# Cross attention with one scores product: exponentials and row sums per head, probabilities normalised on GpSimd and transposed on TensorE

### What does this kernel compute?

```python
    def _L2_xattn_ref(x, latents, shift, scale, ln1_w, ln1_b, ln2_w, ln2_b, Wq, Wkv, Wout):
        DIM = 128
        HEADS = 16
        DIM_HEAD = 64
        INNER = HEADS * DIM_HEAD
        ...
        b = x.shape[0]
        xn = layernorm(x, ln1_w, ln1_b)
        ln = layernorm(latents, ln2_w, ln2_b)
        q = ln @ Wq
        kv = xn @ Wkv
        k, v = jnp.split(kv, 2, axis=-1)
        ...
        q = q * (1.0 + scale[:, None, :, None]) + shift[:, None, :, None]
        attn_scale = DIM_HEAD ** (-0.5)
        qk = jnp.einsum('bihd,bjhd->bhij', q.astype(jnp.float32), k.astype(jnp.float32)) * attn_scale
        attn = jax.nn.softmax(qk, axis=-1).astype(v.dtype)
        out = jnp.einsum('bhij,bjhd->bihd', attn, v)
        out = out.reshape(b, -1, INNER)
        return out @ Wout
    ...
    x = x + _L1_ffn_ref(...)
    x = x + _L2_xattn_ref(ctx_1024, _layernorm(x, axis=-1), fside_Bx16_0, fside_Bx16_0, ...)
    x = x + _L2_ffn_ref(_layernorm(x, axis=-1), ...)
```

### Which lines change?

The scores are computed once, queries on the partitions. The attention scale moves into the scaling of the queries. ScalarE takes the exponentials straight from those banks, one head (128x128) at a time, with the head's negated maxima as bias and the row sums as a second output. VectorE takes reciprocals of the eight sums of a half; GpSimd multiplies the 128x1024 probabilities of a half with them; TensorE transposes them head by head; VectorE copies the transposed banks to SBUF for `weigh`. The products with ones, the turned scores, the split and the transpose of the maxima are gone. ScalarE copies the output instead of VectorE normalising it. The projections alternate between two banks, and the order of work on each engine is new.

```diff
-    ones = arena.take(DH)
-    nm = arena.take(2 * H)
-    nm2 = [arena.take(P, BF16) for _ in range(2)]
-    nmT = [arena.take(P, BF16) for _ in range(2)]
+    nm, total, share = (arena.take(2 * H) for _ in range(3))
+    probs = [arena.take(H * P) for _ in range(2)]
     pT = [[arena.take(GT) for _ in range(2)] for _ in range(2)]
-    rsum = arena.take(GT)
     aoT = arena.take(H * DH)
 
-    nat_bank, turned_bank = (bank[0], bank[6]), (bank[2], bank[3])
-    Q0, K0, Q1, K1, V0, V1 = range(6)
+    nat_bank, turned_bank, proj_bank = (bank[0], bank[6]), (bank[2], bank[3]), (bank[1], bank[5])
...
+        def turn_in(g, b):
+            p.wait_ge(vp.sem, vp.at(g, 2 * (b - GB + 1)))
+            nc.gpsimd.tensor_copy(cT[:, b % GB * P:(b % GB + 1) * P], cnT[:, ds((g * GB + b) * P, P)]).then_inc(ct.sem, 1)
+
+        def normalise(g, b, half):
+            p.wait_ge(inv.sem, inv.at(g, 2 * b + half + 1))
+            rows3 = probs[b % 2][:, half * 2 * GT:(half + 1) * 2 * GT].rearrange("p (h k) -> p h k", k=P)
+            at = b % 2 * H + half * 8
+            nc.gpsimd.tensor_tensor(rows3, rows3, share[:, at:at + 8].unsqueeze(2).to_broadcast([P, 8, P]),
+                                    ALU.mult).then_inc(norm.sem, 1)
+
+        def step(g, b):
+            normalise(g, b, 1)
+            if more(g, b + 2):
+                turn_in(g, b + 2)
+            if more(g, b + 1):
+                normalise(g, b + 1, 0)
+
...
-        def split_max(g, b, c):
-            n = nm[:, b % 2 * H:b % 2 * H + H]
-            v.wait_ge(nmt.sem, nmt.at(g, b - 1))
-            v.wait_ge(mx.sem, mx.at(g, 4 * b + 4))
-            ...
-
-        def normalise(g, b, half, c):
-            v.wait_ge(av.sem, av.at(g, 4 * b + 2 * half + 2))
-            c.link(nc.vector.reciprocal(rsum, bank[5]))
-            v.wait_ge(yd.sem, yd.at(g, b))
-            nc.vector.tensor_tensor(aoT[:, half * GT:(half + 1) * GT], bank[4], rsum, ALU.mult).then_inc(aon.sem, 1)
...
+        def invert(g, b, half):
+            v.wait_ge(ex.sem, ex.at(g, 2 * b + half + 1))
+            at = b % 2 * H + half * 8
+            nc.vector.reciprocal(share[:, at:at + 8], total[:, at:at + 8]).then_inc(inv.sem, 1)
+
+        def copy_turned(g, b, half):
+            for part in range(2):
+                v.wait_ge(tp.sem, tp.at(g, 4 * b + 2 * half + part + 1))
+                v.wait_ge(av.sem, av.at(g, 2 * (b - 1) + half + 1))
+                nc.vector.tensor_copy(pT[half][part], turned_bank[part]).then_inc(pc.sem, 1)
 
...
-        def step(g, b, c):
+        def step(g, b):
             if more(g, b + 1):
                 row_max(g, b + 1, 0)
-                scale_q(g, b + 1, 1)
+            invert(g, b, 1)
+            copy_turned(g, b, 0)
+            if more(g, b + 2):
+                scale_q(g, b + 2, 0)
             if b:
-                normalise(g, b - 1, 1, c)
+                update(g, b - 1)
+            if more(g, b + 1):
+                invert(g, b + 1, 0)
+            copy_turned(g, b, 1)
             if more(g, b + 1):
                 row_max(g, b + 1, 1)
-                split_max(g, b + 1, c)
-            if b:
-                update(g, b - 1)
             if more(g, b + 2):
-                scale_q(g, b + 2, 0)
-            normalise(g, b, 0, c)
-
...
         def natural(g, b, half):
             t.wait_ge(qd.sem, qd.at(g, 2 * b + 1 + half))
-            t.wait_ge(kvc.sem, kvc.at(g, 4 * b + 1 + half))
-            t.wait_ge(mx.sem, mx.at(g, 4 * b + 2 * half))
+            t.wait_ge(kc.sem, kc.at(g, 2 * b + 1 + half))
+            t.wait_ge(ex.sem, ex.at(g, 2 * b + half))
...
-        def turn_max(g, b):
-            ...
-
-        def turned_scores(g, b, half):
-            t.wait_ge(nmc.sem, nmc.at(g, b + 1))
-            t.wait_ge(ex.sem, ex.at(g, 4 * b + 2 * half))
+            ins.then_inc(nat.sem, 1)
+
+        def turn(g, b, half):
+            t.wait_ge(norm.sem, norm.at(g, 2 * b + half + 1))
+            for part in range(2):
+                t.wait_ge(pc.sem, pc.at(g, 4 * b + 2 * half + part - 1))
+                for i in range(4):
+                    ins = nc.tensor.transpose(turned_bank[part][:, i * P:(i + 1) * P],
+                                              probs_of(b, half, part)[:, i * P:(i + 1) * P], core.ident)
+                ins.then_inc(tp.sem, 1)
+
...
+        def project_v(g, b, half, queries):
+            if queries:
+                t.wait_ge(*((kc.sem, kc.at(g, 2 * queries)) if half else (qd.sem, qd.at(g, 2 * queries))))
             else:
...
+            t.wait_ge(ct.sem, ct.at(g, b + 1))
+            nc.tensor.matmul(proj_bank[half], cT[:, b % GB * P:(b % GB + 1) * P], wv[:, half * GT:(half + 1) * GT],
+                             start=True, stop=True).then_inc(vp.sem, 1)
 
         def weigh(g, b, half):
-            t.wait_ge(ex.sem, ex.at(g, 4 * b + 2 * half + 2))
-            t.wait_ge(kvc.sem, kvc.at(g, 4 * b + 4))
+            t.wait_ge(pc.sem, pc.at(g, 4 * b + 2 * half + 2))
+            t.wait_ge(vc.sem, vc.at(g, 2 * b + 2))
             t.wait_ge(aon.sem, aon.at(g, 2 * b + half))
             for i in range(4):
                 for part in range(2):
                     at = b % GB * H * DH + (2 * (half * 4 + i) + part) * DH
-                    nc.tensor.matmul(bank[4][rows(part), i * P:(i + 1) * P], v_rows[:, at:at + DH],
-                                     pT[half][part][:, i * P:(i + 1) * P], start=True, stop=True)
-            for part in range(2):
-                nc.tensor.matmul(bank[5][rows(part), :], ones, pT[half][part], start=True, stop=True).then_inc(av.sem, 1)
-
...
         def step(g, b):
-            turned_scores(g, b, 0)
             if more(g, b + 1):
                 natural(g, b + 1, 0)
-                project(g, b + 1, Q1)
+            turn(g, b, 0)
             if b:
-                weigh(g, b - 1, 1)
-            if more(g, b + 1):
-                project(g, b + 1, K1)
-            turned_scores(g, b, 1)
+                project_out(g, b - 1)
+            if more(g, b + 2):
+                project(g, b + 2, Q0, b + 1)
+                project(g, b + 2, K0, b + 1)
+            weigh(g, b, 0)
+            turn(g, b, 1)
             if more(g, b + 1):
                 natural(g, b + 1, 1)
-                project(g, b + 1, V0)
-            if b:
-                project_out(g, b - 1, 0)
+            if more(g, b + 2):
+                project(g, b + 2, Q1, b + 1)
+                project(g, b + 2, K1, b + 1)
+            weigh(g, b, 1)
             if more(g, b + 1):
-                project(g, b + 1, V1)
-            if b:
-                project_out(g, b - 1, 1)
-            if more(g, b + 2):
-                project(g, b + 2, Q0)
-            weigh(g, b, 0)
-            if more(g, b + 1):
-                turn_max(g, b + 1)
-            if more(g, b + 2):
-                project(g, b + 2, K0)
-
-        t.wait_ge(set_, 3)
-        for k in (Q0, K0, Q1, K1, V0, V1):
-            project(0, 0, k)
+                for half in range(2):
+                    project_v(g, b + 1, half, b + 3 if more(g, b + 2) else 0)
+
...
         def exps(g, b, half):
-            a.wait_ge(st.sem, st.at(g, 4 * b + 2 * half + 2))
-            a.wait_ge(av.sem, av.at(g, 4 * (b - 1) + 2 * half + 2))
+            a.wait_ge(mx.sem, mx.at(g, 2 * b + half + 1))
+            a.wait_ge(tp.sem, tp.at(g, 4 * (b - 2) + 2 * half + 2))
             for part in range(2):
-                nc.scalar.activation(pT[half][part], turned_bank[part], ACT.Exp, scale=SCALE).then_inc(ex.sem, 1)
+                cols = heads(b, half, part)
+                for i in range(4):
+                    ins = nc.scalar.activation(probs_of(b, half, part)[:, i * P:(i + 1) * P],
+                                               nat_bank[part][:, i * P:(i + 1) * P], ACT.Exp,
+                                               bias=nm[:, cols.start + i:cols.start + i + 1],
+                                               accum_out=total[:, cols.start + i:cols.start + i + 1])
+            ins.then_inc(ex.sem, 1)
+
+        def copy_out(g, b, half):
+            a.wait_ge(av.sem, av.at(g, 2 * b + half + 1))
+            a.wait_ge(yd.sem, yd.at(g, b))
+            nc.scalar.activation(aoT[:, half * GT:(half + 1) * GT], bank[4], ACT.Copy).then_inc(aon.sem, 1)
 
         def step(g, b):
-            exps(g, b, 0)
+            if b:
+                copy_out(g, b - 1, 1)
             if more(g, b + 1):
-                copy_k(g, b + 1, 1)
-            exps(g, b, 1)
+                exps(g, b + 1, 0)
+            if more(g, b + 2):
+                copy_k(g, b + 2, 0)
+            copy_out(g, b, 0)
+            if more(g, b + 1):
+                exps(g, b + 1, 1)
+            if more(g, b + 2):
+                copy_k(g, b + 2, 1)
             if more(g, b + 1):
                 copy_v(g, b + 1, 0)
                 copy_v(g, b + 1, 1)
-                copy_max(g, b + 1)
-            if more(g, b + 2):
-                copy_k(g, b + 2, 0)
 
```

(123 more changed lines are left out.)

48 lines of the change are left out of this document (24 added, 24 removed).

### What does the profiler show before the change?

How to read it: one execution, slowest core, us unless ns; L and a number is a source line. 1 busy time by engine, 2 the same in 40 slices (tenths; PEclk the granted TensorE clock), 3 DMA queues, 4 the chain that set the end, 5 groups by cost and what they waited for, 6 DMA issues and landing times.

```text
span 3382.4 us, 74104 instructions
## 1 busy us (share of the span) xinstructions
PE 2249.1 (66%) x25288; PEld 1811.8 (54%) x25289; DVE 1746.1 (52%) x4405; ACT 1092.1 (32%) x2141; POOL 961.6 (28%) x1140
## 2 busy tenths in 40 slices
PE   4988688888844864999999649532221456666660
PEld 3666487788832552777777536321111235655660
DVE  3565577777763336788888544444445222111125
ACT  2333276777731322222222113121111113323330
POOL 1111310000134352000000033234555515555551
PEclk9899698998957985999999759655555678777775
DMA  1000000000031121000000311200112222222215
GB/s 72 1 0 1 24 15 14 14 14 14 17 105 46 50 66 33 2 0 0 0 0 0 111 48 31 104 20 31 38 39 72 60 65 76 71 71 71 76 52 224
DMA packets 123058, 147.91 MB, mean 44 GB/s; under 512 B 27199, under 2 KB 103547, under 8 KB 121147
## 3 DMA queue, kind: packets, MB, share of 16 engines
q1 hardware_dynamic: 97779, 98.63, 10.0%
q0 software_dynamic: 25088, 46.59, 4.2%
HBM read 90.24 MB, written 59.36 MB: 44 GB/s over the span
## 4 chain that ended last, share of the span: by engine, by line
PE 40%; DVE 23%; issue 17%; another core or an unknown queue 8%; ACT 5%; SPq 2%; POOL 2%; DVEq 2%; DMA 1%; ACTq 0%; POOLq 0%
PE psum L2153 4%; DVE scratch L1274 3%; PE psum L2173 3%; PE psum L819 3%; PE psum L837 3%; PE psum L1374 2%; PE psum L2147 2%; PE psum L1368 2%; PE psum L1395 2%; ACT scratch L926 2%; PE psum L427 1%; DVE scratch L2492 1%; SPq L1950 1%; PE psum L2127 1%
## 5 line engine op out<-in xcount | busy, mean ns | idle before, releaser
L2469 DVE COPY scratch<-psum 88x512 f32<-88x512 f32 (+2 forms) x156 | 107.4, 688 | 568.6 <-remote 287.4
L2000 POOL DMA_INDIRECT m_sorted_x<-scratch x352 | 341.9, 971 | 127.9 <-issue 112.0
L926 ACT ACTIVATE scratch<-psum 128x1024 bf16<-128x1024 f32 x320 | 322.8, 1051 | 25.0 <-PE psum L819 24.1
L2023 POOL DMA_INDIRECT m_y<-xnT,scratch x224 | 220.2, 983 | 354.5 <-ACT xnT L2265 291.3
L2153 PE MATMUL psum<-scratch,xnT 128*128 x784 | 220.9, 436 | 125.9 <-issue 77.9
L819 PE MATMUL psum<-scratch 128*128 128x128 bf16 x2560 | 212.7, 230 | 64.9 <-ACT scratch L926 48.5
L2023 POOL DMA_INDIRECT m_y<-scratch x200 | 196.6, 983 | 176.9 <-ACT scratch L2265 121.7
L837 PE MATMUL psum<-scratch 128*128 128x32 bf16 x7680 | 245.7, 178 | 0.1
L2153 PEld LDWEIGHTS psum<-scratch,xnT 128*128 128x128 f32 x784 | 160.6, 244 | 155.9 <-issue 146.8
L837 PEld LDWEIGHTS psum<-scratch 128*128 128x128 bf16 x7680 | 231.4, 97 | 0.2 <-ACT scratch L926 0.2
L2173 PE MATMUL psum<-scratch 88*128 (+2 forms) x1248 | 190.0, 301 | 60.4 <-ACT scratch L2265 32.1
(11 more groups left out here) (350 smaller groups left out, 5236.4 us busy)
## 6 DMA issues: line engine op xcount, KB each, us to landing
scratch<-m_sorted_x SPq DMA_DIRECT2D x432, 65.0 KB, 1.8
scratch<-m_y SPq DMA_DIRECT2D x16, 1024.0 KB, 6.0
scratch<-in_m_up SPq DMA_DIRECT2D x1, 5808.0 KB
m_sorted_x<-scratch POOLq DMA_INDIRECT x352
m_sorted_x<-in_m_pad SPq DMA_DIRECT2D x83, 65.0 KB
scratch<-scratch SPq DMA_DIRECT2D x32, 168.0 KB, 2.5
scratch<-in_ctx SPq DMA_DIRECT2D x2, 2048.0 KB, 11.1
scratch<-m_y SPq DMA_DIRECT2D x16, 256.0 KB, 2.8
```

The source lines that it names most:

```text
L926: nc.scalar.activation(oh[n % 4], places_at[n % 2], ACT.Relu).then_inc(rla.sem, 1)
L2000: nc.gpsimd.indirect_dma_start(out=sorted_x, out_offset=bass.IndirectOffsetOnAxis(ap=index[i][:, n:n + 1], axis=0), in_=staged[i][:, n * R ...
L2023: nc.gpsimd.indirect_dma_start(out=y_rows, out_offset=bass.IndirectOffsetOnAxis(ap=y_index[q][:, i:i + 1], axis=0), in_=ys[q % RING][:, i ...
L2469: nc.vector.tensor_copy(hTs[u % 2][0:rows], bank[6 + u % 2][0:rows, :]).then_inc(hc.sem, 1)
```

### What were the times without the change?

| | |
|---|---|
| time, median of 3 runs | 3078.65 us (3078.62 to 3094.9) |
| span of the profiled execution | 3382.4 us |
| PE busy over the span | 2249.1 us (66%) |
| DVE busy | 1746.1 us (52%) |
| ACT busy | 1092.1 us (32%) |
| POOL busy | 961.6 us (28%) |
| L1274 DVE RECIPROCAL, 128x512 | 64 times 3357 ns |
| L1258 DVE TENSOR_REDUCE, row maxima of 128x512 | 128 times 680 ns |
| L1466 ACT exponentials, 128x512 | 128 times 595 ns |
| L332 POOL TENSOR_TENSOR, 128x512 f32 (another stage) | 32 times 1042 ns |
| L2469 DVE copy of a 128x512 f32 PSUM bank (another stage) | 40 times 692 ns |

### What did the forecast say?

TensorE bound the kernel before; afterwards a ring through the score banks, 8.1 + 1.05 + 1.3 + 3.2 + 0.6 + 1.0 + 0.2 = 15.45 us, would save 1.5 us times 32 = 48 us, giving 3031 us, range 2980 to 3078.

### What happened to the run time?

Run time went down by 3.1%.

The changed kernel took 2985.73 us (median of 4 runs, 2980.28 to 2992.32) against 3085.69 us for the kernel before (4 runs, 3078.62 to 3094.9): a ratio of 0.9685, 95% interval 0.9653 to 0.9718, and 100 us less.

What follows compares the result with a forecast made beforehand.

Steps and rivals of the forecast that it cites:

- TensorE is the bound: Attention stage before the change: TensorE limits it, busy 247.21 of 250 us at clock 1.00, with VectorE busy 201.58.
- TensorE's work falls to 14.1 us: TensorE per sequence: 4.7 us of products and about 0.2 of turning maxima go, sixteen f32 transposes add about 2.1.
- the new ring through scores, maxima, exponentials, K copy and second V projection: Expected next limit per sequence, a chain of waits through the single pair of score banks: 15.45 us.
- the work ahead of the second half's scores: First term of the 15.45 us: the second half's scores can start only about 8.1 us into the step.
- fill and drain about even out: Start and end of the stage: no net gain or loss counted beside the 48 us from the steps.
- neither VectorE nor GpSimd binds after the change: Per sequence, VectorE loses 6.7 us of reciprocals and gains 2.8 of bank copies, GpSimd gets about 4; neither limits.
- The way to the other side: Row sums on ScalarE cost a further 0.25 us per head, making 0.65; ring 17.5 us, TensorE loses clock, 3097 us.

### Why was the prediction right, and where it missed?

The forecast was 3031 us (2980 to 3078), a gain of 48 us; the gain was 100. Direction and range held, the range by 6 us; the size was half.

**The main cause.** Before the change one sequence (a step) took 16.94 us, and three limits lay close together: TensorE's work, 16.71 us (measured with the reciprocals replaced by copies, TensorE then busy all the time); the one PSUM bank that the Q, K and V projections share, so that each waits for the reader of the last, 16.48 us (measured with the reciprocals and the products with ones both gone); and VectorE with its 3.36 us reciprocals and its order of work, 16.09 us (measured with two banks and without those products). The change lifts all three at once, and that is why it gains. Fewer of the lifts bring less than half of it: with copies in place of the reciprocals alone the kernel took 3058.85 us, without the products with ones alone 3066.02 (before: 3079.13), with both 3044.73 (before: 3076.03), without the products and with a second bank but the reciprocals kept 3034.31 (before: 3080.33). All three, with the scores still computed twice, bring 2981.62 us against 3079.24 and a step of 14.92 us: 98 us, as much as the whole change. Computing the scores once cuts TensorE's work further, to 13.79 us, but a new ring (a closed chain of waits) through VectorE and ScalarE holds the step at 14.84. That this lies beside 14.92 is chance.

**Step: "TensorE is the bound".** True to a part: it was busy 247.21 of 250 us. But the forecast read this as the only limit, and without the products with ones, some 1.8 us of TensorE's work (16.71 less 14.92), the step fell by just 0.4. That it did no harm is because the change lifted the others as well, the second bank among them, which the forecast did not name: there it had luck. The Trainium skill, page "Perfetto Trace Analysis", section "Matmuls", says that independent matmul groups should rotate through different PSUM banks, so that one is emptied while the next is filled; these runs agree, with a step of 16.48 us for one bank and 14.92 for two, the rest being equal but for 0.26 us in each of VectorE's copies.

**Step: TensorE's work falls to 14.1 us.** Nearly: 13.79, measured with the K copy moved earlier, when TensorE never paused. Sixteen f32 transposes cost 2.04 us (1.02 for eight), so 0.13 each, against the 2.1 forecast. The Trainium skill, page "TensorE: Matmul & The Clock Gate", section "Part 4: PE-mode transpose", gives about 275 ns for one transpose within a kernel, in bf16; a single f32 one shows 281 ns here. With the transposes in its steps the granted clock was 1.00. The same section says that the full clock does not engage for transpose mode; no run here has transposes alone, and among 11.75 us of other work in a step of 13.79 the clock stayed at 1.00.

**Step: the new ring through scores, maxima, exponentials, K copy and second V projection.** Right, and it binds: moving the K copy between the exponentials took the step from 14.84 to 13.79 us and 31 us off the time. Its size was forecast as 15.45. Two terms were too large: the work ahead of the second half's scores (7.73 us, not 8.1) and the exponentials (eight in 2.9 us, not 3.2, with heads 0.35 us apart and not 0.40); the K copy added 0.5, not 0.6. So a step saved 2.1 us, not 1.5, and the 28 full steps gave 59 us where the forecast's 1.49 us each would have given 42.

**Step: "fill and drain about even out".** This failed, and it is the larger miss: the start of the stage up to its first result (fill) and the last three results (drain) gave 15.5 and 21.4 us, 37 of the 96 in this stage. In the fill, one bank makes each of six projections but the first wait for the reader of the last, and the clock rises later for it: at the lower level, 1.2 GHz, a projection of Q or K takes 2.09 us, at 2.4 GHz 1.16. That level lasted 21 to 32 us into the fill in the four kernels with one bank, and 4 to 7 us in the six with two. A second bank alone took the fill from 58.4 to 41.0 us, some 8 of the 17 us by the clock. In the drain the kernel before has nothing to put beside its reciprocals: four stand in the chain of waits between 1882.22 and 1910.64 us, and TensorE, idle meanwhile, takes 3.79 us for each of the last two output projections, which take 1.78 in the steps. With copies in their place the last three updates of x took 35.1 us in place of 51.8.

**Step: neither VectorE nor GpSimd binds after the change.** Right. With GpSimd's product made twice the step stayed at 14.84 us and the time at 2982.49 (2985.73 with it made once). VectorE's busy share fell to 54%, though its row maxima are 1.4 us of the ring.

**The way to the other side** was a row sum that costs 0.25 us a head. It cost 0.09 (eight exponentials took 2.90 us with the sums and 2.17 without), and taking it out of the changed kernel brought 2955.21 us.

### What carries over to other kernels?

An engine that is busy 99% of a stretch need not be the only limit: before its work is cut, work out the next rings (each shared buffer, with the engine that empties it) and see by how much they fall short of it; here the next two were 0.2 and 0.6 us away, and cutting some 1.8 us of TensorE's work alone took 0.4 us off the step. Fill and drain deserve a sum of their own: an operation that hides in the steady step stands open there, waits of 0.7 to 1.6 us kept TensorE at its lower clock in the fill, and here the two made over a third of the gain. When several heads' work goes through one in-order engine, put the short copy that another engine waits for between the heads and not behind them; that was worth 31 us.

### What did the hardware show that was not expected?

- The reciprocal is the dear operation of VectorE here: 3357 ns for 128x512 against 0.69 us for a copy of the same bank, and 195 ns for 128x8. From the second size to the first this is about 6.3 ns an element of each partition ((3357 - 195) / 504; the larger one reads PSUM, the smaller SBUF). The Trainium skill, page "VectorE: DVE Perf Modes", section "First, the fixed hardware budget", says that the reciprocal is an iterated division with a repeat count of 8. The traces agree that it takes several times as long as a copy, though about five times and not eight.
- An exponential with row sum shows as two instructions, 377 and 216 ns, yet heads follow each other every 0.35 us: most of the read of the sum runs beside the next exponential. Without the sums they follow every 0.25 us.
- A second bank brings the clock back sooner. With one, TensorE paused 0.7 to 1.6 us before each projection, and the granted clock stayed at 0.50 for the first 21 us of the fill; with two, it ran four projections without a pause, and the clock was 1.00 after 5 us.
- In the drain of the kernel before, with TensorE idle for 2.7 and 4.2 us ahead of the last two output projections, the same 16 matrix records took 3.79 us in place of 1.78, and the granted clock of 1881.4 to 1915.5 us was 0.70. In the changed kernel's last 30 us (1750 to 1780) it was 1.00: the higher of the two levels, 2.4 GHz, was held there although TensorE was busy only 25.39 of the 30 us. The waits for the reciprocals go with the lower clock: with the second bank and without the products with ones it was 0.87 and 0.71 in the last two steps with the reciprocals, and 1.00 and 0.80 with copies in their place. How much of the drain's gain is the clock and how much the shorter waits was not tried apart.
